# Mixture-of-experts stage of a graph layer: dispatching row numbers in place of rows

## The diff under test

Update no longer scatters rows of z. It stores z twice in order (in two halves `ZR` rows apart) and scatters the 4-byte number of each row into a list `ids`, an area per expert; setup fills the list with numbers of spare rows, and the node phase writes 2560 spare rows of zeros to z. The route phase is gone: the expert phase works out owner and start of the 64 tiles from the experts' counts, then per tile loads 128 numbers, gathers those rows of z with an indirect DMA, and scatters the results to `outs` at the same numbers, with the expert's second bias already added. Combine reads both halves of `outs` in order; ScalarE weighs them, TensorE sums them with z, and its loop is unrolled. The first 24 edge gathers are issued by GpSimd at the end of the node phase. For the space, `pair`, `roll` (node) and the head tiles (update) share memory with other tiles, and the tile `zeros` is gone.

```diff
@@ setup_phase
+                sp.wait_ge(spare_made, 2)
+                sp.dma_start(d["ids"][0:NE * CAP, :].rearrange("(e j) a -> e (j a)", e=NE), spare_ids[:, :]).then_inc(spare_kept, 16)
+                sp.dma_start(d["ids"][NE * CAP:IDS, :].rearrange("(e j) a -> e (j a)", e=NE), rest_ids[:, :]).then_inc(spare_kept, 16)
@@ node_phase, GpSimd
                 pool.wait_ge(acc_cleared, FB + 1)
+                for p in range(2):
+                    pool.wait_ge(p_stored[p], 16 * ((NT + 1 - p) // 2))
+                for slot in range(2 * G):
+                    gather_rows(nc, c, d, ahead["hid"], ahead["rows_in"], slot // G, slot % G)
@@ node_phase, SyncE
+                sp.wait_ge(acc_cleared, 1)
+                sp.dma_start(d["z"][N:N + SPARE, :].rearrange("(k n) e -> n k e", n=P),
+                             c["acc"][:, 0, 0:D].unsqueeze(1).to_broadcast([P, SPARE // P, D])).then_inc(spare_kept, 16)
@@ node_phase, TensorE
+                pe.wait_ge(acc_cleared, 1)
                 for bank in ps_s + [ps_tail]:
-                    nc.tensor.matmul(bank[:, :], c["zeros"][:, 0:P], c["zeros"][:, :], start=True, stop=False, skip_group_check=True)
+                    nc.tensor.matmul(bank[:, :], c["acc"][:, 0, 0:P], c["acc"][:, 0, 0:512], start=True, stop=False, skip_group_check=True)
@@ edge
+def gather_rows(nc, c, d, hid, rows_in, q, u):
+    n = G if q < NQ - 1 else GE
+    slot = (q % 2) * G + u
+    for lane in range(LANES):
+        r = edge_rows(n, lane, u)
+        col = q * LANES * G + lane * n + u
+        nc.gpsimd.indirect_dma_start(
+            out=hid[slot][0:r, lane, :], out_offset=None, in_=d["proj"][:, :],
+            in_offset=bass.IndirectOffsetOnAxis(ap=c["src"][0:r, col:col + 1].bitcast(U32), axis=0)).then_inc(rows_in[slot][lane // 2], 16)
...
-            for q in range(NQ):
+            for q in range(2 if first else 0, NQ):
...
+                    gather_rows(nc, c, d, hid, rows_in, q, u)
@@ update_phase
-                    sp.dma_start(d["z"][f * P:f * P + r, :], z[b][0:r, :]).then_inc(stored[b], 16)
+                    for k in range(2):
+                        sp.dma_start(d["z"][k * ZR + f * P:k * ZR + f * P + r, :], z[b][0:r, :]).then_inc(stored[b], 16)
...
                     pool.wait_ge(s["row_ready"], e + 1)
-                    pool.wait_ge(s["z_ready"], e + 1)
                     for k in range(2):
                         nc.gpsimd.indirect_dma_start(
-                            out=d["rows"][:, :], out_offset=bass.IndirectOffsetOnAxis(ap=row[b][0:r, k:k + 1].bitcast(U32), axis=0),
-                            in_=z[b][0:r, :], in_offset=None).then_inc(placed[b], 16)
+                            out=d["ids"][:, :], out_offset=bass.IndirectOffsetOnAxis(ap=row[b][0:r, k:k + 1].bitcast(U32), axis=0),
+                            in_=id_of[0:r, e, k:k + 1], in_offset=None).then_inc(placed[b], 16)
@@ route_phase: removed whole
@@ expert_phase (DEEP is 8, BUFS is 4)
+                load_set(sp, a, w, 0)
+                sp.dma_start(w["b2_all"][:, :, :].rearrange("n e h -> n (e h)"), rows(a["eb2"], P, NE * D)).then_inc(b2_in, 16)
...
+                pe.wait_ge(plan_made, 1)
+                for k in range(2):
+                    last = nc.tensor.matmul(ps_plan[0:1, k * MT:(k + 1) * MT], plan[0:MT, k:k + 1], c["ident"][0:MT, 0:MT], start=True, stop=True)
+                last.then_inc(plan_turned, 1)
...
-                    act.dma_start(z[p][:, :], d["rows"][bass.ds(start, P), :]).then_inc(z_in[p], 16)
+                    if known(t, DEEP):
+                        act.wait_ge(y_out[p], 16 * i)
+                    act.dma_start(ids[p][:, :], d["ids"][bass.ds(start, P), :]).then_inc(ids_in[p], 16)
...
-                    nc.vector.tensor_copy(y[p][:, :], ps_y[p][:, :]).then_inc(y_ready, 1)
+                    nc.vector.tensor_tensor(y[p][:, :].unsqueeze(1), ps_y[p][:, :].unsqueeze(1), w["b2_all"][:, bass.ds(e, 1), :], ALU.add).then_inc(y_ready, 1)
...
+                link(nc.vector.tensor_tensor(tiles_i[:, :], c["fill"][:, :], later[:, :], ALU.subtract))
+                link(nc.vector.tensor_scalar(tiles_i[:, :], tiles_i[:, :], P.bit_length() - 1, None, ALU.arith_shift_right))
...
+                nc.vector.tensor_copy(c["owner"][:, :], ps_plan[0:1, 0:MT])
+                nc.vector.tensor_copy(c["start"][:, :], ps_plan[0:1, MT:2 * MT]).then_inc(plan_ready, 1)
...
+                def gather(t, i, p):
+                    pool.wait_ge(ids_in[p], 16 * (i + 1))
+                    if known(t, BUFS):
+                        pool.wait_ge(turned, t - BUFS + 1)
+                    carry_wait(pool, c["carrier_pool"])
+                    nc.gpsimd.indirect_dma_start(
+                        out=z[p][:, :], out_offset=None, in_=d["z"][:, :],
+                        in_offset=bass.IndirectOffsetOnAxis(ap=ids[p][:, 0:1].bitcast(U32), axis=0)).then_inc(z_in[p], 16)
+                def scatter(t, i, p):
+                    pool.wait_ge(y_ready, t + 1)
+                    carry_wait(pool, c["carrier_pool"])
+                    nc.gpsimd.indirect_dma_start(
+                        out=d["outs"][:, :], out_offset=bass.IndirectOffsetOnAxis(ap=ids[p][:, 0:1].bitcast(U32), axis=0),
+                        in_=y[p][:, :], in_offset=None).then_inc(y_out[p], 16)
...
-                    pool.dma_start(d["outs"][bass.ds(t * P, P), :], y[p][:, :]).then_inc(y_out[p], 16)
+                    if known_before(t, MT - BUFS + 1):
+                        gather(*ahead_of(t, i, p, BUFS - 1))
+                    scatter(t, i, p)
@@ combine_phase (QUEUE is 3; gathers, idx, mix, share and shareT are gone)
+                    sp.dma_start(o1[q][0:r, 0:n, :], pair_rows(d["outs"], j)).then_inc(outs_in[q], 16)
+                    sp.dma_start(o2[q][0:r, 0:n, :], pair_rows(d["outs"], j, ZR)).then_inc(outs_in[q], 16)
...
+                    sp.dma_start(xr[q][0:r, 0:n, :], pair_rows(d["xr"], j)).then_inc(xr_in[q], 16)
...
+                    for k, o in enumerate((o1, o2)):
+                        for s in range(n):
+                            last = nc.scalar.activation(o[q][0:r, s, :], o[q][0:r, s, :], ACT.Copy, scale=c["mix_w"][0:r, k, 2 * j + s:2 * j + s + 1])
...
+                        nc.tensor.matmul(ps[q][0:r, s, :], c["ident"][0:r, 0:r], c["z_all"][0:r, 2 * j + s, :], start=(s == 0), stop=False, skip_group_check=True)
+                    pe.wait_ge(weighted, j + 1)
+                    for k, o in enumerate((o1, o2)):
+                        for s in range(n):
+                            last = nc.tensor.matmul(ps[q][0:r, s, :], c["ident"][0:r, 0:r], o[q][0:r, s, :], start=False, stop=(k == 1), skip_group_check=True)
...
+                        last = nc.vector.bn_stats(stats[p][0:r, s, :], ps[q][0:r, s, :])
+                        last = nc.vector.bn_aggr(mv[p][0:r, s, :], stats[p][0:r, s, :])
+                        last = nc.vector.scalar_tensor_tensor(res[q][0:r, s, :], ps[q][0:r, s, :], mv[p][0:r, s, 0:1], gamma_all[0:r, :], ALU.subtract, ALU.mult)
...
+                        last = nc.vector.scalar_tensor_tensor(res[q][0:r, s, :], res[q][0:r, s, :], rstd[p][0:r, s:s + 1], xr[q][0:r, s, :], ALU.mult, ALU.add)
```

More of the change, by code:

```diff
@@ L46 @@
 MT = (2 * N + NE * (P - 1)) // P
-DEEP = 4
+DEEP = 8
+BUFS = 4
 SET = 2
-CAP = N + P
-assert MT % DEEP == 0 and NE % SET == 0
+CAP = (N + P - 1) // P * P + P
+SPARE = (NE + BUFS) * P
+ZR = N + SPARE
+IDS = NE * CAP + MT * P
+assert MT % DEEP == 0 and DEEP % BUFS == 0 and NE % SET == 0 and MT == NE * BUFS
 SCALE = float(HD) ** 0.25
@@ L299, in node_phase @@
         sharp = l.sb("sharp", [P, 2 * H])
-        pair = [l.sb(f"pair{j}", [P, NF // HD, ROLL]) for j in range(2)]
-        roll = [l.sb(f"roll{j}", [P, NF]) for j in range(2)]
+        spare = feat[1][:, :, :].rearrange("n h f -> n (h f)")
+        pair = [spare[:, j * 2 * NF:j * 2 * NF + NF // HD * ROLL].rearrange("e (d i) -> e d i", i=ROLL) for j in range(2)]
+        roll = [spare[:, (4 + j) * NF:(5 + j) * NF] for j in range(2)]
+        assert NF // HD * ROLL <= 2 * NF and H >= 6
         by_row = l.sb("by_row", [P, 2, TW])
@@ L698, in edge_phase @@
         attr_in = [l.sem(f"attr_in{p}") for p in range(2)]
-        rows_in = [[l.sem(f"rows_in{s}{j}") for j in range(2)] for s in range(2 * G)]
+        rows_in = ahead["rows_in"]
         everything = (nc, c, a, d, attr, hid, hot, hot_sum, window, ps_h, ps_w, ps_s, sems, attr_in, rows_in)
@@ L1021, in update_phase @@
         xT = [l.sb(f"xT{p}", [P, 2, P]) for p in range(2)]
-        head_a = [l.sb(f"head_a{b}", [P, WIDE]) for b in range(4)]
-        head_b = [l.sb(f"head_b{b}", [P, FB, WIDE]) for b in range(4)]
-        tail = [l.sb(f"tail{p}", [P, WIDE]) for p in range(2)]
+        hid = ahead["hid"]
+        assert (LANES, HID) == (FB, WIDE) and len(hid) == 6
+        head_b = hid[0:4]
+        head_a = [hid[4][:, b, :] for b in range(4)]
+        tail = [hid[5][:, p, :] for p in range(2)]
```

(100 more changed lines are left out.)

502 lines of the change are left out of this document (161 added, 341 removed).

## The computation

```python
def gnn(x, edge_attr, ...):            # x is layer-normed
    e = concatenate([x[row], edge_attr], axis=1)
    e = maximum(e @ W1 + b1, 0.0) @ W2 + b2          # 384 -> 512 -> 128
    agg = segment_sum(e, col) / maximum(cnt, 1.0)
    h = concatenate([x, agg, u[batch]], axis=1)
    h = maximum(h @ W3 + b3, 0.0) @ W4 + b4
    return layernorm(h + x) * gamma + beta

def ffn(x, ...):                       # E = 16 experts, K = 2
    topk_vals, topk_idx = top_k(x @ gate_w + gate_b, K)
    topk_w = softmax(topk_vals)
    h = relu(einsum('bsh,ehf->bsef', x, w1) + b1)    # 256 -> 512
    expert_out = einsum('bsef,efh->bseh', h, w2) + b2
    moe = sum(topk_w[..., None] * take(expert_out, topk_idx))
    y = x + moe
    return (y - mean(y)) / sqrt(var(y) + 1e-5) * gamma + beta

xn = layernorm(x)
x = x + gnn(xn, ...) + mix(xn, ...)    # mix: attention over all nodes
x = x + ffn(layernorm(x), ...)
```

## Where the time went without the edit

| What | Value |
|---|---|
| time, median of 3 runs | 1716.15 us (1715.3 to 1725.2) |
| the profiled execution | 1710.87 us, span 1708.9 us |
| mean granted TensorE clock | 0.936 of full speed |
| PE, DVE, ACT, POOL busy, share of the span | 89%, 63%, 37%, 34% |
| PE busy in 1420 to 1500 us (experts) | 80.00 of 80.00 us, clock 1.00 |
| PE busy in 290 to 316 us (end of node phase); DMA | 18.66 of 26.00 us; 18 GB/s |
| `L1815`, `L1807` and three like them on DVE, one partition (route) | 1.2 us each |
| first of the four `L2110` gathers of a pair (combine) | at 1637.06, 1643.09, 1648.93, 1655.12, 1661.21 us |
| `L2132`, `L2134`, two matmuls of a pair each (combine) | 1.15 to 1.22 us |
| `L2190`, `L2195`, two operations of a pair each (combine) | 0.88 and 0.89 us |
| `gamma_all` load, the first piece of the chain in combine | 1618.23 to 1622.13 us |

### Profiler output for the unedited kernel

How to read it: one execution, slowest core, us unless ns; L and a number is a source line. 1 busy time by engine, 2 the same in 40 slices (tenths; PEclk the granted TensorE clock), 3 DMA queues, 4 the chain that set the end, 5 groups by cost and what they waited for, 6 DMA issues and landing times. The chain is left out here.

```text
span 1708.9 us, 26460 instructions
## 1 busy us (share of the span) xinstructions
PE 1528.9 (89%) x7494; PEld 886.4 (52%) x7495; DVE 1081.3 (63%) x2151; ACT 639.5 (37%) x1217; POOL 577.1 (34%) x643
## 2 busy tenths in 40 slices
PE   5899998699999999999869999999996099999686
PEld 3344443233333333333356777777774099999632
DVE  5888888256666666666546687878776534444266
ACT  1232222244444444444424545454542022323232
POOL 3000000377777777777500010101012411111274
PEclk9999999699999999999979999999997599999855
DMA  3222222498887888888566676666641487222154
GB/s 104 72 86 86 88 91 71 177 304 263 265 262 252 260 265 264 264 261 261 181 146 148 143 164 160 165 160 163 161 108 66 140 271 252 71 71 71 62 149 133
DMA packets 161527, 285.37 MB, mean 167 GB/s; under 512 B 28712, under 2 KB 94621, under 8 KB 161453
## 3 DMA queue, kind: packets, MB, share of 16 engines
q1 hardware_dynamic: 109596, 143.96, 30.0%
q0 software_dynamic: 42640, 132.14, 24.6%
q10 hardware_dynamic: 9216, 8.39, 1.6%
HBM read 238.71 MB, written 45.69 MB: 166 GB/s over the span
## 5 line engine op out<-in xcount | busy, mean ns | idle before, releaser
L783 POOL DMA_INDIRECT e_hid<-proj_kept,n_src x416 | 396.0, 952 | 410.7 <-issue 405.3
L798 PE MATMUL e_ps_h<-n_w1b,e_attr 128*128 128x512 f32 x832 | 393.6, 611 | 25.9 <-DVE e_hid L910 14.1
L910 DVE TENSOR_TENSOR e_hid<-e_ps_h,e_hid 128x1024 f32<-128x1024 f32 x207 | 252.6, 1223 | 150.8 <-PE e_ps_h L798 98.0
L942 ACT ACTIVATE e_hid<-e_hid 128x1024 f32<-128x1024 f32 x207 | 218.6, 1056 | 296.7 <-DVE e_hid L910 295.1
L798 PEld LDWEIGHTS e_ps_h<-n_w1b,e_attr 128*128 128x128 f32 x832 | 148.1, 190 | 274.0 <-issue 165.1
L1692 POOL DMA_INDIRECT rows_kept<-u_z,u_row x50 | 50.2, 1003 | 415.9 <-DVE u_row L1603 386.5
L1958 ACT ACTIVATE m_hT<-m_ps_h,w_b 128x128 f32<-128x128 f32 x256 | 73.1, 368 | 197.5 <-PE m_ps_h L1919 197.5
L1919 PEld LDWEIGHTS m_ps_h<-m_zT,m_w_tile 128*128 128x128 f32 x1024 | 125.9, 194 | 4.9 <-DVE m_zT L1986 1.7
L1195 PE MATMUL u_ps_h<-u_xT,v_w 128*128 128x128 f32 (+1 forms) x800 | 125.6, 281 | 2.2 <-issue 1.2
L1919 PE MATMUL m_ps_h<-m_zT,m_w_tile 128*128 128x128 f32 x1024 | 126.6, 277 | 1.0 <-DVE m_zT L1986 1.0
L1928 PE MATMUL m_ps_y<-w_w,m_hT 128*128 x512 | 120.9, 379 | 0.0
(11 more groups left out here) (310 smaller groups left out, 1974.4 us busy)
## 6 DMA issues: line engine op xcount, KB each, us to landing
e_attr<-in_attrT SPq DMA_DIRECT2D x34, 768.0 KB
u_head_b<-qT_kept SPq DMA_DIRECT2D x96, 256.0 KB
w_w<-in_ew SPq DMA_DIRECT2D x32, 512.0 KB, 5.7
u_head_a<-qT_kept SPq DMA_DIRECT2D x48, 256.0 KB
m_z<-rows_kept ACTq DMA_DIRECT2D x64, 128.0 KB, 2.1
outs_kept<-m_y POOLq DMA_DIRECT2D x64, 128.0 KB, 2.2
e_hid<-proj_kept,n_src POOLq DMA_INDIRECT x416, 4.2
proj_kept<-a_proj SPq DMA_DIRECT2D x24, 256.0 KB, 2.0
```

The source lines that it names most:

```text
L783: nc.gpsimd.indirect_dma_start(out=hid[slot][0:r, lane, :], out_offset=None, in_=d["proj"][:, :], in_offset=bass.IndirectOffsetOnAxis(ap=c ...
L798: last = nc.tensor.matmul(ps_h[j][0:r, lane % 2, :], attr[p][:, at:at + r], w1b[:, :], start=True, stop=True)
L910: last = nc.vector.tensor_tensor(hid[slot][:, 2 * j:2 * j + 2, :], ps_h[j][:, :, :], hid[slot][:, 2 * j:2 * j + 2, :], ALU.add)
L942: last = nc.scalar.activation(hid[slot][:, 2 * j:2 * j + 2, :], hid[slot][:, 2 * j:2 * j + 2, :], ACT.Relu)
```

## Timing with the edit

Change in run time: +3.3%.

The changed kernel took 1776.07 us, the median of 4 runs (1764.76 to 1782.7), against 1715.72 us before. The ratio is 1.0334 with a 95% interval of 1.0264 to 1.0404: slower by about 60 us, where 57 us less was predicted. The profiled execution took 1772.06 us; its span is 1770.0 us.

What follows compares the result with a forecast made beforehand. It took TensorE as the limit of the edge phase after early gathers and of the experts, and transfers, VectorE and TensorE to pace combine. Terms 15 + 22 + 26 - 6 = 57 us off 1716 gave 1659 us, range 1632 to 1688.

Steps and rivals of the forecast that it cites:

- strongest way to the other side: Experts: gathers and scatters queue behind the weight stream, stall TensorE 1.3 us on 64 tiles, 83 us, end 1742; slower: 0.03.
- the step that failed: Expert phase: stays bound by TensorE; two indirect DMAs of 1.25 us per tile fit under its pace of about 3.9 us.
- a term that was missing: Update phase: no cost named for 4-byte scatters; only the second store of z, within 6 us of total costs.
- those 6 us: Costs against the savings: 2.6 MB of zeros at the node phase's start, second store of z, slower last scatter, together.
- The edge phase: Edge: issuing 24 gathers early hands GpSimd 30 us, but TensorE then limits and some overrun the node phase; saves 15 us.
- Route: Route phase, near standstill from about 1322 to 1365 us: a chain of some 20 us remains; saves 22 us.
- Combine: Combine phase: 6.0 us per pair falls to 4.3, saving 22 us over 13 pairs; the opening wait gives 4 more.

## Afterwards

### Why the prediction was wrong

The prediction gave 1659 us, 57 less than before, and put even its strongest way to the other side at 1742; the kernel took 1776.07, about 60 more than before. The main cause is the order of GpSimd's queue in the expert loop, where each gather of rows stands behind a scatter that waits for a result. With that order alone changed, the gather ahead of the scatter, the kernel took 1720.58 us (ratio to before 1.0011, 0.9984 to 1.0038), 55.5 us less. The second cause is the scatter of 4-byte numbers in the update phase. Added alone to the kernel before, it made 1715.82 us into 1753.8. No run has both put right.

- **The experts: the step that failed.** The prediction said that two indirect DMAs of 1.25 us a tile fit under TensorE's pace of about 3.9 us (3.7 in the trace before), so that TensorE stays the limit. That GpSimd has time to spare was right, being busy 41.41 of 80 us, but it says nothing of a loop. The rows of tile t+4 could not be gathered before the result of tile t was there: second products (2.0 us), bias (0.4), wake-up (0.8), scatter (1.3) and 0.3 to the next instruction, a landing (2.8), then the transpose (0.4) and the load of the owner's number (0.5), 8.5 us in all, and 8.76 us in one turn of the trace, for two tiles. That is 4.4 us a tile. The stretch from the first to the last expert product took 297.4 us instead of 237.7. With the gather ahead of the scatter the loop spans three tiles, 2.9 us each, and the stretch took 250.8 us. The landing is the largest piece: the Trainium skill, "DMA: Bandwidth & Descriptors", section "Anatomy of one DMA", gives a transfer issued by GpSimd a fixed part of about 2.0 us however small it is. The trace fits it, with 2.6 us as the shortest and 2.8 us as the median from issue to landing of a gather of 128 rows of 1 KB.
- **The way to the other side: right in part.** It was said that gathers queueing behind the weight stream might cost 1.3 us a tile, 83 us, to end at 1742 us. Most of the stall was not of that kind: from 1500 to 1700 us, when the DMA share was 0.20, a tile still took 4.4 us instead of 3.7, some 31 of the 59.7 us. While the weights streamed in, to 1500 us, a tile took 5.6 us, and some 28 us were lost; with the order changed 13.1 us of the whole loss stayed.
- **The update: a term that was missing.** The swap of rows for numbers was taken as free there, and 6 us were set down for the second store of z, the zeros and a slower last scatter. The stretch from the first to the last first-layer product grew by 36.3 us (421.9 to 458.2). With the second store on another queue it stayed at 460.0 us, without it at 457.8, with memory of their own for the heads at 454.0. With the 4-byte scatters held back to the end of the phase it was 426.0, and with them added to the kernel before 456.7 instead of 421.9. With them in the phase, head loads land late (ScalarE waits 38.3 us for them instead of 12.3), TensorE stops, and its clock falls to 0.50 for a while. The Trainium skill, "DMA: Bandwidth & Descriptors", section "Specifications", says that a transfer engine does a read-modify-write below 512 B. No run here shows whether that is the reason. They show that 4-byte scatters disturb other transfers, and that scatters of 1 KB rows, with which the stretch takes 421.9 us, hardly do.
- **The start: mis-sized.** The 2.6 MB of zeros were part of those 6 us. The first attention sum came 11.2 us later. In the trace the load of the value bias, issued right behind the zeros, holds SyncE's queue for 7.37 us instead of 0.45; TensorE waits 8.1 us for it instead of 1.7, and then takes 3.62 us for four products that took 1.88, at a granted clock of 0.50 instead of 1.00. No run leaves these zeros out. The one that wrote 3.2 MB more of them, a few node tiles later, had 8.4 us more between the first and the last attention sum.
- **The edge phase: right in kind, wrong in the sum.** It was said that 24 early gathers save 15 us, part of them reaching past the node phase's end. The edge products did take 16.5 us less, but the 24 gathers took 30 us and ended 24 us behind the last attention sum, where the phase's first work had come 16 us behind it, and another 7.5 us passed before the phase began, so its first product came 14.8 us later. Undone, the last edge product started at 855.9 us, as with them, and the kernel took 1773.34 us.
- **Route: the removed part mis-sized.** 22 us were expected, as about 43 us of near standstill (1322 to 1365 us) less 20 that remain. What remains was well estimated: from the expert phase's first work to its first product pass 22.8 us. But the removed part was 32.8 us (1335.1 to 1367.9). The time ahead of it belongs to the update phase's end: 8.8 us passed between the last scatter and the next phase, and this wait stayed and was 11.0 us after. So 10.0 us went, 2.2 came, and the whole saved 7.9.
- **Combine: right in direction, too small.** 26 us were expected, 22 from the pairs and 4 from the opening wait, and 36.0 came. Between the last operations of the first and the last tile passed 39.7 us instead of 66.7, 27.0 less. A pair took 3.3 us on average instead of the estimated 4.3, from 5.6 on average, with transfers at up to 323 GB/s and a granted clock of 1.00 where 0.50 had been assumed. The opening, from the last expert product to the first such operation, took 22.6 us instead of 31.8, 9.2 less.

In the sum, from the start of the program to its end: 11.2 + 14.8 - 16.5 - 0.5 + 36.3 - 7.9 + 59.7 - 36.0 = 61.1 us.

### What to carry to other kernels

When an in-order queue gets a prefetch and a store of results, ask what the prefetch stands behind, and add up the latencies around the loop divided by the tiles it spans; busy shares cannot show it. If that comes out longer than the limiting engine's time for a tile, the loop sets the pace. Put the prefetch ahead of the instruction that waits for the current result. Fewer bytes can disturb more: a scatter of 4-byte elements beside a stream of loads with little slack has a price of its own, so move it to where nothing waits for transfers, and move work into a phase's idle tail only as far as the tail is long.

### What the runs showed of the hardware

- Two scatters of 128 numbers of 4 bytes a tile, 25 KB in all, cost the kernel before 38.0 us (1753.8 - 1715.82) when added, and the data packets over 600 ns rose from 99 to 380. They land slowly themselves: 7.3 us in the median there, 8.0 in the changed kernel, where the scatters of 1 KB rows of before take 5.9.
- In a stop of TensorE from 1114.84 to 1117.72 us the granted clock fell: 1.00 in the window from 1115 us, 0.62 in the next, 0.50 in the one after. It stayed at 0.50 until about 1123 us, with TensorE at work again from 1117.72.
- In the combine phase the clock was 0.50 with TensorE busy 35.14 of 40 us before, and 1.00 with it busy 12.70 of 15 us after. The two shares do not tell equal amounts of work, since the same work takes longer at 0.50: four products of the node phase took 3.62 us at 0.50 in the changed kernel and 1.88 us at 1.00 in the kernel before.
